# One context chunk in float16 parts, the context copy and the squares moved on ScalarE, one more result turned by the queue

### What is the reference?

```python
h = tok_mlp(x)                              # (16, 1024, 64)
n = layernorm(h)
s = softmax(einsum('bnd,bmd->bnm', n, n) / sqrt(64))
h = h + einsum('bnm,bmd->bnd', s, n)        # the context
n = layernorm(h).reshape(-1, 64)
a = relu(n @ Wi.T + bi)                     # 128 wide
for l in range(2):                          # an expert for every 256 tokens, and a shared one
    a = relu(a @ Wr[l, e].T + br[l, e] + a @ Ws[l, 0].T + bs[l, 0] + a)
h = h + (a @ Wo.T + bo)
```

### Which lines change?

In turns 3 to 14, chunk 4 of the context is multiplied in float16 parts, high by high, low by high, and high by low, where ScalarE makes the high part of the probabilities and VectorE the low part; the parts of the normalised input are those that the scores use already, now in two buffers. In the late half that chunk comes last. ScalarE copies the context out of PSUM instead of VectorE, and squares for the first layer norm behind the second pair of exponentials instead of the first. The result of sequence 12 is transposed by the queue instead of TensorE.

```diff
+SPLIT_CHUNK = 4
+FIRST_SPLIT = 3
...
+        probs_part = at("probs_part", [P, 2, T], F16, 28 * T)
...
-        hl = sb("hl", [P, NT, 2 * D], F16)
+        hl = sb("hl", [P, 2, NT, 2 * D], F16)
...
+        def in_parts(i, c):
+
+            return c == SPLIT_CHUNK and not (isinstance(i, int) and (i < FIRST_SPLIT or i == B1))
...
             pipeline(sp, turn, *MAIN_LOOP)
+            turned_out(B - 4)
             store(B - 4, Q2)
...
             pipeline(pool, turn, *MAIN_LOOP)
+            add_low(B - 4)
...
+            LATE = (5, 6, 7, SPLIT_CHUNK)
+
             def context(i, q, chunks):
                 for c in chunks:
                     if c == 0:
                         wait(pe, s_ctx, i)
+                    last = c == (SPLIT_CHUNK if chunks == LATE else NT - 1)
+                    if in_parts(i, c):
+                        context_in_parts(i, q, c, last)
+                        continue
...
+            def context_in_parts(i, q, c, last):
+                wait(pe, s_p_lo, i - FIRST_SPLIT + 1)
+                for n, (x_part, p_part) in enumerate(((0, 0), (1, 0), (0, 1))):
+                    for f in range(2):
+                        m = pe.matmul(ps_o[f * D:(f + 1) * D, :], hl[:, q, c, x_part * D:(x_part + 1) * D],
+                                      probs_part[:, p_part, f * HALF:(f + 1) * HALF],
+                                      start=False, stop=(last and n == 2))
+                m.then_inc(s_pv, 1)
...
-                if isinstance(i, int) and i == B1:
-                    y_transposes(B - 4, ps_c)
...
-                    wait(act, s_pv, 8 * (i - 1) + c + 1)
+                    wait(act, s_pv, 8 * (i - 1) + (c + 1 if c < NT // 2 else NT))
...
+            def ctx_out(b):
+                wait(act, s_pv, 8 * (b + 1))
+                wait(act, s_ctxt, b)
+                act.activation(ctx_t[:, :], ps_o[:, :], ACT.Identity).then_inc(s_ctx, 1)
+
+            def probs_high(i):
+                wait(act, s_exp, 8 * i + SPLIT_CHUNK + 1)
+                act.activation(probs_part[:, 0, :], probs[:, SPLIT_CHUNK, :], ACT.Identity).then_inc(s_p_hi, 1)
...
                 if has(0) and not begun:
                     exps(i, q, 0)
-                if has(2) and not begun:
-                    square(n1, xsq, i + 2)
+                if has(-1):
+                    ctx_out(i - 1)
                 if has(-2):
                     inner_relus(i - 2)
                 if has(0):
                     exps(i, q, 1)
+                if has(2) and not begun:
+                    square(n1, xsq, i + 2)
...
                 if has(0):
                     exps(i, q, 2)
+                if has(0) and in_parts(i, SPLIT_CHUNK):
+                    probs_high(i)
                 if has(-3):
                     add_bo(i - 3, ps_c[:, :])
...
             def norm_x(b, q):
+                wait(dve, s_pv, 8 * (b - 1))
                 norm(0, n1, b, xn[:, q, :])
-                if not isinstance(b, int) or b >= 1:
-                    dve.wait_ge(s_hilo[1 - q], (b - 1 - (1 - q)) * 8 + 16)
-                dve.tensor_copy(hl[:, :, 0:D], tiles(xn[:, q, :])).then_inc(n1["hi"], 1)
+                wait(dve, s_hilo[q], (b - q) * 8)
+                dve.tensor_copy(hl[:, q, :, 0:D], tiles(xn[:, q, :])).then_inc(n1["hi"], 1)
...
-            def ctx_out(b):
-                wait(dve, s_pv, 8 * (b + 1))
-                wait(dve, s_ctxt, b)
-                dve.tensor_copy(ctx_t[:, :], ps_o[:, :]).then_inc(s_ctx, 1)
+            def probs_low(i):
+                wait(dve, s_p_hi, i - FIRST_SPLIT + 1)
+                dve.tensor_tensor(probs_part[:, 1, :], probs[:, SPLIT_CHUNK, :], probs_part[:, 0, :], ALU.subtract)\
+                   .then_inc(s_p_lo, 1)
...
-                if has(-1):
-                    ctx_out(i - 1)
...
+                if has(2) and not begun:
+                    squares(0, n1, i + 2, xsq)
                 if has(-4):
                     result_turned(i - 4, q)
-                if has(2) and not begun:
-                    squares(0, n1, i + 2, xsq)
...
                 if has(-1):
                     norm_y(i - 1)
-                if has(-3) and not (isinstance(i, int) and i == B1):
+                if has(0) and in_parts(i, SPLIT_CHUNK):
+                    probs_low(i)
+                if has(-3):
                     split_y(i - 3)
...
-            result(B - 4, Q2, ps_c[:, :], batch(h_all, B - 4))
-            ctx_out(B1)
             attended(B1, Q1)
+            result_turned(B - 4, Q2)
             squares(1, n2, B1, ysq)
```

More of the change, by code:

```diff
@@ L244, in tower @@
         s_pv = sem("s_pv")
+        s_p_hi = sem("s_p_hi")
+        s_p_lo = sem("s_p_lo")
         s_ctx = sem("s_ctx")
@@ L400, in turned @@
                 sp.dma_start_transpose(hi_lo[:, q, :].rearrange("p (k t) -> p k t", t=P),
-                                       hl[:, :, :].rearrange("p k d -> p (k d)")).then_inc(s_hilo[q], 16)
+                                       hl[:, q, :, :].rearrange("p k d -> p (k d)")).then_inc(s_hilo[q], 16)
             def swap(b, q):
@@ L535, in low_x @@
             def low_x(b, q):
-                low(n1, xn[:, q, :], hl[:, :, 0:D], hl[:, :, D:2 * D], b)
+                low(n1, xn[:, q, :], hl[:, q, :, 0:D], hl[:, q, :, D:2 * D], b)
             def low_y(b):
@@ L707, in context @@
                         m = pe.matmul(ps_o[f * D:(f + 1) * D, :], xn[:, q, c * D:(c + 1) * D],
-                                      probs[:, c, f * HALF:(f + 1) * HALF], start=(c == 0), stop=(c == NT - 1))
+                                      probs[:, c, f * HALF:(f + 1) * HALF], start=(c == 0), stop=last)
                     m.then_inc(s_pv, 1)
+            def context_in_parts(i, q, c, last):
[6 more added lines that the diff above has]
+                m.then_inc(s_pv, 1)
             def ctx_transposes(b):
+                if isinstance(b, int) and b == 0:
+                    pe.wait_ge(s_h, B)
                 wait(pe, s_ctx, b + 1)
-                wait(pe, s_out if isinstance(b, int) and b == B1 else s_y, b - 2)
+                wait(pe, s_y, b - 2)
                 for j in range(NT // 2):
@@ L778, in y_transposes @@
                 m.then_inc(s_ytt, 1)
-            EARLY, LATE = range(NT // 2), range(NT // 2, NT)
+            EARLY = range(NT // 2)
             def filling_turn(i, q):
@@ L1001, in add_bo @@
                 wait(act, s_wo, b + 1)
-                if isinstance(b, int) and b >= B3:
-                    wait(act, s_ytt, b - B3 + 1)
+                if isinstance(b, int) and b > B3:
+                    wait(act, s_ytt, b - B3)
                 else:
@@ L1046, in wide_bias @@
                 return wide[n][:, g, 2 * H + layer:2 * H + layer + 1]
+            ctx_out(B1)
             inner_relus(B2)
@@ L1325, in result @@
             def result(b, q, bank, x_m):
-                wait(dve, s_ytt, b - B + 5)
+                wait(dve, s_ytt, b - B3 + 1)
                 wait(dve, s_mid, b + 1)
```

### Where does the old version spend its time?

One profiled execution on the slowest core, in us unless ns is written; L12 is line 12 of the kernel. 1 busy time (PEld: TensorE's weight loads), 2 busy tenths in 40 slices (PEclk: granted clock), 3 DMA queues, 4 the chain that ended last, 5 costly groups with the idle time before them and its releaser, 6 DMA issues.

```text
span 337.8 us, 7329 instructions
## 1 busy us (share of the span) xinstructions
PE 329.6 (98%) x2136; PEld 137.7 (41%) x2136; DVE 266.3 (79%) x471; ACT 254.5 (75%) x496; POOL 155.2 (46%) x163
## 2 busy tenths in 40 slices
PE   6999999999999999999999999999999999999995
PEld 2333432333444344444434344444343434343553
DVE  6989898776777888888888887978788887846553
ACT  1579876677877878787979788787878787777772
POOL 6303320364554556555664647273736374614210
PEclk9999999999999999999999999999999999999999
DMA  4600420235335436353535344445443444534403
GB/s 106 227 17 1 82 45 2 40 84 95 96 65 125 96 83 135 81 116 86 124 93 115 87 112 106 109 93 125 93 112 87 114 100 119 123 108 111 99 0 93
DMA packets 76490, 31.29 MB, mean 93 GB/s; under 512 B 65766, under 2 KB 74216, under 8 KB 76344
## 3 DMA queue, kind: packets, MB, share of 16 engines
q1 hardware_dynamic: 74420, 28.36, 36.2%
q0 software_dynamic: 320, 2.38, 2.0%
q10 hardware_dynamic: 1732, 0.33, 0.4%
HBM read 2.68 MB, written 4.46 MB: 21 GB/s over the span
## 4 chain that ended last, share of the span: by engine, by line
PE 89%; DVE 3%; issue 2%; ACT 2%; SPq 2%; DMA 1%; DVEq 0%; ACTq 0%
PE ps_o L707 32%; PE ps_s L623 25%; PE ps_a L735 3%; PE ps_c L770 3%; PE ps_c L715 3%; PE ps_c L587 2%; PE ps_a L753 2%; PE ps_a L756 2%; PE ps_b L756 2%; PE ps_b L753 2%; PE ps_b L754 2%; PE ps_a L754 2%; PE ps_o L632 2%; PE ps_a L632 1%; ACT probs L947 1%
## 5 line engine op out<-in xcount | busy, mean ns | idle before, releaser
L967 ACT ACTIVATE probs<-ps_s 128x1024 f32<-128x1024 f32 x128 | 130.4, 1035 | 10.8 <-PE ps_s L623 8.3
L707 PE MATMUL ps_o<-probs,xn 128*64 128x512 f32 x512 | 118.0, 599 | 0.0
L623 PE MATMUL ps_s<-lo_hi,hi_lo 64*128 64x512 f16 x256 | 76.7, 378 | 0.0
L623 PE MATMUL ps_s<-hi_lo,lo_hi 64*128 64x512 f16 x256 | 75.8, 378 | 0.0
L527 POOL TENSOR_TENSOR lnstat<-lnstat,minus_half 128x8 f32<-128x8 f32 x31 | 60.6, 1956 | 2.4
L707 PEld LDWEIGHTS ps_o<-probs,xn 128*64 128x64 f32 x512 | 33.5, 136 | 66.7 <-issue 59.5
L1289 DVE SCALAR_TENSOR_TENSOR h_lo<-h,h_hi 128x512 f16<-128x512 f32 x56 | 48.4, 864 | 5.8
L533 POOL TENSOR_TENSOR hl<-xn,hl 128x512 f16<-128x512 f32 x16 | 18.5, 1158 | 67.1 <-DVE hl L1265 67.1
L623 PE MATMUL ps_s<-hi_lo 64*128 64x512 f16 x128 | 48.1, 376 | 0.0
L623 PE MATMUL ps_s<-lo_hi 64*128 64x512 f16 x128 | 48.1, 376 | 0.0
L1284 DVE TENSOR_SCALAR h_hi<-h 128x512 f16<-128x512 f32 x56 | 29.9, 534 | 15.8 <-ACT h L990 15.8
(11 more groups left out here) (213 smaller groups left out, 592.6 us busy)
## 6 DMA issues: line engine op xcount, KB each, us to landing
wsel<-table SPq DMA_DIRECT2D x56, 129.0 KB, 2.0
lo_hi<-hi_lo SPq DMA_DIRECT2D x32, 128.0 KB, 2.3
out_h<-y_out SPq DMA_DIRECT2D x15, 256.0 KB, 2.6
stage<-in_experts POOLq DMA_DIRECT2D x1, 2064.0 KB, 7.8
wide<-stage SPq DMA_DIRECT2D x8, 129.0 KB, 2.0
hi_lo<-hl SPq DMA_TRANSPOSE x16, 3.1
yn_t<-hl SPq DMA_TRANSPOSE x15, 3.1
y_turned<-y_part SPq DMA_TRANSPOSE x12, 3.1
```

Source lines behind the costliest of these rows:

```text
L623: m = pe.matmul(ps_s[:, c % 2, f * HALF:(f + 1) * HALF], keys[f][:, c * P:(c + 1) * P], queries[f][:, f * HALF:(f + 1) * HALF], start=(n = ...
L707: m = pe.matmul(ps_o[f * D:(f + 1) * D, :], xn[:, q, c * D:(c + 1) * D], probs[:, c, f * HALF:(f + 1) * HALF], start=(c == 0), stop=(c == ...
L967: act.activation(probs[:, c, :], ps_s[:, c % 2, :], ACT.Exp, scale=float(D) ** -0.5, accum_out=denom[:, q, c:c + 1]).then_inc(s_exp, 1)
```

### What were the times without the change?

| | before |
|---|---|
| time, median of 3 runs | 340.12 us (340.11 to 340.53) |
| the profiled execution, its own time | 340.0 us |
| its span in the profile | 337.8 us |
| TensorE matmul busy | 329.6 us, 98% |
| VectorE busy | 266.3 us, 79% |
| ScalarE busy | 254.5 us, 75% |
| GpSimd busy | 155.2 us, 46% |
| granted TensorE clock | 0.999 |
| TensorE in the chain that ended last | 89% of the span |

### Did it help?

About level: a run takes 0.22% more time than it did.

The changed kernel takes 341.11 us (median of 12 runs, 339.90 to 342.14), the kernel before 340.45 us (12 runs, 340.11 to 340.63). The ratio is 1.0022, 95% interval 1.0013 to 1.0031: a little slower, where 336.8 us was forecast. The profiled execution took 340.86 us, its span is 338.8 us against 337.8.

What follows compares the result with a forecast made beforehand. The prediction took TensorE to bound the kernel where the change acts: 3.0 us from the float16 chunks and about 0.4 us from the last turn's transposes, 3.4 us off 340.12, gave 336.8 us, range 335.7 to 338.9.

Steps and rivals of the forecast that it cites:

- TensorE bounds the kernel and the chunk in float16 saves 0.25 us in each of 12 turns: Context, turns 3 to 14: one of eight chunks falls from 0.90 to 0.65 us on TensorE, 3.0 us in all.
- The forecast's rival: Float16 context chunk: halves not side by side, six passes take 1.3 us instead of 0.90; about 344.5 us, slower 0.12.
- All of it on the chain: Context, turns 3 to 14: the whole 3.0 us saved on TensorE shortens the chain that sets the kernel's time.
- VectorE's subtraction of about 1.4 us is harmless: VectorE gives up a 0.68 us copy for a subtraction of about 1.4 us, needed only late in the next turn.
- ScalarE has room for the copy and the cast: Each turn, ScalarE's context copy (about 0.69 us) and float16 cast (about 1.0 us), 1.7 us, fit into 3.25 us idle.
- The transposes that leave TensorE in the last turn give 0.4 us: Last turn: one result's transposes leave TensorE, 0.66 us with overlap, about 0.4 us of the engine's order.

### Why was the prediction wrong?

The main cause: all that TensorE won, 2.76 us by turn 15, was waited away at one place, the inner layer (the first of the feed-forward network) of that turn, where TensorE stood 2.84 us for the transposed input of sequence 13. Behind the idle time its clock was down to half, which cost 1.4 to 1.6 us more. The transpose was late for two reasons together: VectorE's new subtraction slowed the chain that leads to it, and weight loads stood ahead of it on the queue. With the wide weight loads issued later on the queue, so that this transpose left at 294.15 instead of 297.62, the changed kernel took 336.34 us; with VectorE's new subtraction put behind the split of the result, it took 337.00 us.

- *TensorE bounds the kernel and the chunk in float16 saves 0.25 us in each of 12 turns.* Right in mechanism: the two column halves run side by side, and the lead in the trace is 2.76 us after 12 turns, 0.23 us a turn. The float16 chunk takes 0.75 us to the next instruction, where 0.65 was forecast. The forecast's rival, six passes one after the other and 344.5 us, did not occur.
- *All of it on the chain.* This is the step that failed. It took TensorE's lack of waits in a steady turn for the whole story. In turn 14 of the kernel before the transposed input was issued 5.84 us ahead of its use and needs 3.1 us to land, so 2.7 us were to spare, less than the gain that was forecast; in turn 15 TensorE already waited 0.17 us for it, so nothing was. What TensorE won ahead of that point could count only if the transpose came earlier by as much, and it did not: the transposes for turns 14 and 15 were issued at 277.19 and 297.62, before at 277.18 and 297.66.
- *VectorE's subtraction of about 1.4 us is harmless, since the context needs it late in the next turn.* It takes 1.22 us and its reader never waits for it. But only its reader was looked at, not the engine beside it: GpSimd's subtraction of the second layer norm, which begins 0.17 us after it in the trace, went from 1.2 to 2.07 us in every turn from 3 to 14. It lies on a circle that leads once a turn from one transpose of TensorE's input over the queue, GpSimd and VectorE to the next; with the slow subtraction the circle took 17.51 us, a little more than the 17.42 from one inner layer to the next. With the order of VectorE's subtraction and its split of the result changed, and no work less, GpSimd's subtraction took 1.2 to 1.4 us, the circle 17.31, the transposes came 2.4 us earlier and the wait fell to 0.53 us.
- *ScalarE has room for the copy and the cast.* Right. With both in place, and the weight loads out of the way, the kernel took 336.34 us and the profile shows no wait of TensorE in the loop.
- *The transposes that leave TensorE in the last turn give 0.4 us.* Right: from the start of the outer layer to that of the next expert layer it is 2.36 us (311.23 to 313.59) instead of 2.86 (309.68 to 312.54), 0.50 us.
- *Not foreseen at all: the clock.* From the inner layer to the outer one of turn 15 it was 8.82 us before and 10.46 us after, 1.64 us more; the granted clock was 0.63 over the 4.63 us behind the wait. With dummy matmuls in the idle time the clock stayed at 1.00, the outer layer came 1.49 us earlier and the kernel took 339.72 us. The Trainium skill says in "TensorE: Matmul & The Clock Gate", Part 1, that the low rate is the default and activity releases it. The trace agrees with the second half: the granted clock is low behind the idle time and 1.00 again from 305.40 on, TensorE having worked without a gap in between. The first half no run here shows, since the granted clock is 1.00 from the start of the trace.

The sum for the span, from these terms: 2.76 won, 0.17 of the old wait gone and 0.50 of the transposes, against 2.84 waited and 1.64 at the low clock, is 1.05 us more; the spans say 1.0 (338.8 against 337.8). Without the wait and its clock the same terms give 3.4 us less, and that is what the kernel with the later loads shows: a span of 334.4 us.

The same weight loads cost the kernel before nothing: with them issued later it took 341.20 us, not less than its 340.44. There TensorE came to the inner layer only at 300.7, when the transpose landed anyway.

What stays open: the transpose of the scores' input in turn 14, issued 1.39 us behind another (283.95 and 285.34; before 283.95 and 286.23), landed after 4.66 us instead of 3.1 and held the queue ahead of the weight loads. The difference, 1.5 us, is an estimate of its part in the 2.84 us waited. The closeness alone does not explain it: with the order of the two VectorE steps changed the two stood as close (281.52 and 282.91), and the second landed in 3.1 us. Why it was slow was not tried.

### What carries over to other kernels?

Before a gain on the busiest engine is put on the sum, ask for each of its inputs how long before its use it lands, in the last turns too, where extra work stands on the queue; the smallest of these spare times caps the gain, unless the input itself comes earlier with it. Here the trace of before showed 2.7 us to spare in a steady turn and none in turn 15; with the transpose issued in time the gain counted in full (336.34 us). A new instruction is judged not by its reader alone but also by what runs beside it: VectorE and GpSimd got into one another's way here, and the order of two VectorE steps was worth 4 us. A wait on TensorE costs more than itself when the clock falls behind it: here 1.4 to 1.6 us on top of 2.84.

### What did the runs show of the hardware?

VectorE and GpSimd seem to exclude one another where the subtractions and the split told of above meet, and whoever starts first runs at its usual length. With VectorE's subtraction first (291.73, 1.22 us long) GpSimd's, begun at 291.90, ended at 293.97, 1.02 us after VectorE was done; undisturbed it takes 1.15 us. VectorE's next step, a split that takes 0.42 us alone, then took 1.38 us and ended just behind GpSimd. In the kernel with VectorE's subtraction put behind the split, the split runs first. VectorE's timeline there:

```profile
291.00 0.42 DVE L1353 TENSOR_SCALAR y_part<-y_t 128x512 f16<-128x512 f32 x1
291.45 1.53 DVE L1355 SCALAR_TENSOR_TENSOR y_part<-y_part,y_t 128x512 f16<-128x512 f16 x1
```

GpSimd's subtraction begins at 291.16, beside the first, and takes 1.27 us (to 292.43); the second step of the split, 0.69 us in the changed kernel, takes 1.53 us and ends 0.55 us behind it. The Trainium skill says in "SBUF — State Buffer", section "SBUF: two separate sides", that the pair of ports the two engines share is an exclusive lock, and that the first to start, GpSimd or a VectorE instruction with two inputs from SBUF or in a two-port mode, holds it for the whole instruction; these rows agree.

The clock did not fall equally far in every run: ten of the twelve runs of the changed kernel had a mean granted clock of 0.994 or 0.995 and took 340.71 to 342.14 us, the two with 0.998 and 1.000 took 340.45 and 339.90 us.
